# A graph network's edge phase: edge features of two neighbouring tiles turned in one transpose, first-layer weights split into outward and inward less outward

**Profile.** How to read it: one execution, slowest core, us unless ns; L and a number is a source line. 1 busy time by engine, 2 the same in 40 slices (tenths; PEclk the granted TensorE clock), 3 DMA queues, 4 the chain that set the end, 5 groups by cost and what they waited for, 6 DMA issues and landing times. The chain is left out here.

```text
span 4754.5 us, 120189 instructions
## 1 busy us (share of the span) xinstructions
PE 4241.1 (89%) x35383; PEld 3563.0 (75%) x35383; DVE 3738.6 (79%) x14871; ACT 3025.4 (64%) x6323; POOL 3786.9 (80%) x2349
## 2 busy tenths in 40 slices
PE   4588889999999999999999999999999999999965
PEld 3366668887778888778887878887788788888753
DVE  7466678877788888888888878888888888888865
ACT  5688886666666666666666766666666665555222
POOL 5388888888888888888888888888888888888860
PEclk8799999999999999999999999999999999999987
DMA  7788787777677777777767777767777776667567
GB/s 276 251 149 149 147 161 137 132 134 130 122 145 134 135 131 128 142 133 134 133 131 136 137 128 137 135 123 147 133 129 135 129 141 117 119 114 122 78 132 253
DMA packets 1081823, 674.89 MB, mean 142 GB/s; under 512 B 732592, under 2 KB 960821, under 8 KB 1078844
## 3 DMA queue, kind: packets, MB, share of 16 engines
q1 hardware_dynamic: 622520, 540.92, 41.6%
q0 software_dynamic: 331296, 79.09, 26.2%
q10 hardware_dynamic: 127370, 47.16, 4.0%
HBM read 493.24 MB, written 173.48 MB: 140 GB/s over the span
## 5 line engine op out<-in xcount | busy, mean ns | idle before, releaser
L1421 POOL DMA_INDIRECT flow<-flow_sb,slot_u x2296 | 3696.0, 1610 | 740.2 <-issue 640.8
L1233 PE MATMUL ps_s<-tile_sb,hot 128*128 128x193 bf16 x14988 | 1510.1, 248 | 166.2 <-DVE hot L1119 109.2
L1233 PEld LDWEIGHTS ps_s<-tile_sb,hot 128*128 128x128 bf16 x14988 | 1287.3, 99 | 237.7 <-DVE hot L1119 173.9
L1119 DVE TENSOR_SCALAR hot<-count,offset 128x768 bf16<-128x768 uint16 (+5 forms) x3278 | 1089.2, 391 | 9.1 <-PE ps_s L1233 3.8
L1271 PE MATMUL ps_z<-w_second,hidden 128*128 128x128 f32 x6256 | 873.4, 283 | 98.2 <-ACT hidden L1362 97.6
L1271 PEld LDWEIGHTS ps_z<-w_second,hidden 128*128 128x128 f32 x6256 | 773.1, 194 | 126.5 <-ACT hidden L1362 124.5
L1281 PE MATMUL ps_h<-maskedT,w_edge 128*128 128x512 f32 x1564 | 831.8, 614 | 15.6 <-DVE maskedT L1127 15.1
L1127 DVE TENSOR_TENSOR maskedT<-ps_t,dir_sb 128x512 f32<-128x512 f32 x782 | 533.9, 683 | 356.0 <-PE ps_t L1291 347.8
L1362 ACT ACTIVATE hidden<-ps_h 128x512 f32<-128x512 f32 x782 | 460.3, 589 | 377.0 <-PE ps_h L1284 375.1
L1161 DVE SCALAR_TENSOR_TENSOR same<-keys_sb,col,tri 128x128 f32<-128x128 uint16 x2296 | 668.3, 344 | 13.1 <-DMA keys_sb<-row_keys 9.4
L1347 ACT ACTIVATE both<-ps_z 128x512 f32<-128x512 f32 x782 | 458.4, 586 | 343.3 <-PE ps_z L1271 336.1
(11 more groups left out here) (135 smaller groups left out, 3834.9 us busy)
## 6 DMA issues: line engine op xcount, KB each, us to landing
keys_sb<-row_keys SPq DMA_DIRECT2D x574, 256.0 KB
edges_sb<-in_edge_attr SPq DMA_DIRECT2D x782, 128.0 KB
order_sb<-order_keys SPq DMA_DIRECT2D x208, 256.0 KB
dir_sb<-dir_rows SPq DMA_DIRECT2D x1564, 32.0 KB
stash<-in_order ACTq DMA_DIRECT2D x208, 196.0 KB
tile_sb<-stash SPq DMA_DIRECT2D x104, 392.0 KB
flow<-flow_sb,slot_u POOLq DMA_INDIRECT x2296
keys_sb<-row_keys SPq DMA_DIRECT2D x208, 128.0 KB
```

The source lines that it names most:

```text
L1119: nc.vector.tensor_scalar(hot[:, u % HOT, needed], keep["count"][:, needed], offset[:, c % 2, at:at + 1], None, ALU.is_equal).then_inc(hot ...
L1233: last = nc.tensor.matmul(ps_s[:, q % 3, side * SPAN:(side + 1) * SPAN], hot[:, u % HOT, b * P:(b + 1) * P], tile_sb[:, unit["lot"] % FIN, ...
L1421: pool.indirect_dma_start(out=tables[c], out_offset=bass.IndirectOffsetOnAxis(ap=slot_u[:, k % FLOWS, t:t + 1], axis=0), in_=flow_sb[:, k ...
```

**Old kernel.**

- time, median of 3: 4752.52 us
- profiled execution: its own time / its span: 4756.57 us / 4754.5 us
- TensorE products busy: 4241.1 us (89%)
- TensorE weight loads busy: 3563.0 us (75%)
- VectorE busy: 3738.6 us (79%)
- ScalarE busy: 3025.4 us (64%)
- GpSimd busy: 3786.9 us (80%)
- granted TensorE clock, mean: 0.973

**Task.**

```python
h = jnp.maximum(_layernorm(x, axis=-1), 0.0)
edge_in  = jnp.concatenate([h[col], edge_attr], axis=1)                     # 400000 x 128
flow_out = segment_sum(_mlp2(edge_in, Wo1, bo1, Wo2, bo2) * (row < col), row)
flow_in  = segment_sum(_mlp2(edge_in, Wi1, bi1, Wi2, bi2) * (row > col), row)
x = x + _mlp2(jnp.concatenate([flow_in, flow_out], axis=1), Wn1, bn1, Wn2, bn2)
```

**Change tried.** The 512 edges' features are transposed straight from the loaded buffer, two tiles (2 x 64 columns) in one 128x128 transpose, so there are two transposes for each group, not four, and `ps_t` has 256 columns. VectorE makes `maskedT`'s upper 64 partitions (features times "inward" mask) in two instructions of 64 partitions x 256; after it ScalarE copies the plain features into the lower 64, also in two. The first layer's weights become outward below and inward less outward above (`w_split`). `paired` goes, and one mask row is kept for each group, broadcast to 128 partitions, instead of two.

```diff
@@ prepare, ScalarE
-                for d, (scale, bias) in enumerate(((-1.0, 1.0), (1.0, 0.0))):
-                    act.activation(dirs[:, b, d, :].rearrange("q (t p) -> q p t", t=TILES),
-                                   out_r[:, b, :].rearrange("q (p t) -> q p t", t=TILES),
-                                   ACT.Copy, scale=scale, bias=bias).then_inc(dirs_made, 1)
+                act.activation(dirs[:, b, :].rearrange("q (t p) -> q t p", t=TILES),
+                               out_r[:, b, :].rearrange("q (p t) -> q t p", t=TILES),
+                               ACT.Copy, scale=-1.0, bias=1.0).then_inc(dirs_made, 1)
@@ prepare, VectorE
+                nc.vector.tensor_tensor(keep["w_split"][FEAT:P, :], keep["w_split"][FEAT:P, :],
+                                        keep["w_edge"][FEAT:P, :], ALU.subtract)
@@ edge phase
+        def by_tile(row, odd):
+            return row.rearrange("f (u o e) -> f u o e", u=2, e=P)[:, :, odd, :]
@@ edge phase, SyncE
-                    sp.wait_ge(paired_made, i - 3)
+                    sp.wait_ge(transposed, i - 3)
...
-                for d in range(2):
-                    sp.dma_start(dir_sb[d * FEAT:(d + 1) * FEAT, r, :],
-                                 dir_rows[group:group + 1, d * GROUP:(d + 1) * GROUP]
-                                 .to_broadcast([FEAT, GROUP])).then_inc(keys_in[r], 16)
+                sp.dma_start(dir_sb[:, r, :], dir_rows[group:group + 1, :].to_broadcast([P, GROUP])
+                             ).then_inc(keys_in[r], 16)
@@ edge phase, VectorE
-                nc.vector.tensor_tensor(maskedT[:, n % 2, :], ps_t[:], dir_sb[:, n % 4, :],
-                                        ALU.mult).then_inc(maskedT_made, 1)
+                for odd in range(2):
+                    came = slice(odd * FEAT, (odd + 1) * FEAT)
+                    last = nc.vector.tensor_tensor(
+                        by_tile(maskedT[FEAT:P, n % 2, :], odd),
+                        ps_t[came, :].rearrange("f (u e) -> f u e", e=P),
+                        by_tile(dir_sb[came, n % 4, :], odd), ALU.mult)
+                last.then_inc(maskedT_made, 1)
@@ edge phase, TensorE
                     pe.wait_ge(maskedT_made, b + 1)
+                    pe.wait_ge(plain_made, b + 1)
...
-                    nc.tensor.matmul(ps_h[:], keep["w_edge"][:], maskedT[:, b % 2, :], start=True, stop=False)
+                    nc.tensor.matmul(ps_h[:], keep["w_split"][:], maskedT[:, b % 2, :], start=True, stop=False)
...
-                    pe.wait_ge(paired_made, a + 1)
+                    pe.wait_ge(edges_in[a % 4], turns(a))
                     if a >= 1:
-                        pe.wait_ge(maskedT_made, a)
-                    for t in range(TILES):
+                        pe.wait_ge(plain_made, a)
+                    for u in range(2):
                         last = nc.tensor.transpose(
-                            ps_t[:, t * P:(t + 1) * P],
-                            paired[:, a % PAIREDS, t, :, :].rearrange("p d f -> p (d f)"), ident[:])
+                            ps_t[:, u * P:(u + 1) * P],
+                            edges_sb[:, a % 4, 2 * u:2 * u + 2, :].rearrange("p t f -> p (t f)"), ident[:])
@@ edge phase, ScalarE
-            def pair(n):
-                act.wait_ge(edges_in[n % 4], turns(n))
-                if n >= PAIREDS:
-                    act.wait_ge(transposed, n - PAIREDS + 1)
-                act.activation(paired[:, n % PAIREDS, :, :, :], edges_sb[:, n % 4, :, :].unsqueeze(2)
-                               .to_broadcast([P, TILES, 2, FEAT]), ACT.Copy).then_inc(paired_made, 1)
-            pair(0)
+            def plain(n):
+                act.wait_ge(transposed, n + 1)
+                act.wait_ge(maskedT_made, n + 1)
+                for odd in range(2):
+                    last = act.activation(by_tile(maskedT[0:FEAT, n % 2, :], odd),
+                                          ps_t[odd * FEAT:(odd + 1) * FEAT, :]
+                                          .rearrange("f (u e) -> f u e", e=P), ACT.Copy)
+                last.then_inc(plain_made, 1)
             for i in range(N + 5):
                 a, b, c, d, e = (i - k for k in range(5))
-                if plan.at(i + 1):
-                    pair(i + 1)
+                if plan.at(b):
+                    plain(b)
```

More of the change, by code:

```diff
@@ L53 @@
 SAMES = 5
-PAIREDS = 2
 BOTHS = 3
@@ L246, in gnn_kernel @@
     row_keys = dram("row_keys", (sh.blocks * P, 2 * GROUP), U16)
-    dir_rows = dram("dir_rows", (sh.blocks * P, 2 * GROUP), U8)
+    dir_rows = dram("dir_rows", (sh.blocks * P, GROUP), U8)
     order_keys = dram("order_keys", (sh.sorted_blocks * P, GROUP))
@@ L267, in gnn_kernel @@
             "w_edge": sb("w_edge", [P, HID]),
+            "w_split": sb("w_split", [P, HID]),
             "w_second": sb("w_second", [P, 2 * FEAT]),
@@ L385, in prepare @@
         rows_u = dst_i[:].bitcast(U16).rearrange("q b (k e) -> q b k e", k=2)
-        dirs_from = sums.shape[1] - 2 * NB * GROUP // (4 * FEAT)
+        dirs_from = sums.shape[1] - NB * GROUP // (4 * FEAT)
         dirs = sums[:, dirs_from:, :].rearrange("p j f -> p (j f)").bitcast(U8).rearrange(
-            "p (b k e) -> p b k e", k=2, e=GROUP)
+            "p (b e) -> p b e", e=GROUP)
         assert dirs_from >= 82 + SORTED * TILES // FEAT
@@ L466, in prepare @@
         block = ctx.enter_context(nc.Block())
-        N_WEIGHTS = 14
+        N_WEIGHTS = 16
         N_CONST = 9
@@ L526, in _ @@
                                  rows_u.rearrange("q b k e -> q b (k e)")).then_inc(rows_stored, 16)
-                    sp.wait_ge(dirs_made, 2 * NB)
-                    sp.dma_start(dir_rows.rearrange("(b q) k -> q b k", q=P),
-                                 dirs.rearrange("q b k e -> q b (k e)")).then_inc(rows_stored, 16)
+                    sp.wait_ge(dirs_made, NB)
+                    sp.dma_start(dir_rows.rearrange("(b q) e -> q b e", q=P), dirs).then_inc(rows_stored, 16)
             clear_tables(sp, keep["zeros"], pieces, tables_zeroed, EARLY + PER_STEP * steps, len(pieces))
@@ L591, in _ @@
                 (keep["w_edge"][0:FEAT, :], Wi1[FEAT:2 * FEAT, :]), (keep["w_edge"][FEAT:P, :], Wo1[FEAT:2 * FEAT, :]),
+                (keep["w_split"][0:FEAT, :], Wo1[FEAT:2 * FEAT, :]), (keep["w_split"][FEAT:P, :], Wi1[FEAT:2 * FEAT, :]),
                 (keep["w_second"][:, 0:FEAT], Wi2), (keep["w_second"][:, FEAT:2 * FEAT], Wo2),
@@ L925, in edge_phase @@
         col = sb("col", [P, 4, 2 * TILES])
-        paired = sb("paired", [P, PAIREDS, TILES, 2, FEAT])
         onehot = sb("onehot", [P, 2, GROUP], BF16)
@@ L951, in edge_phase @@
         found_all = sb("found_all", [1, 1])
-        ps_t = ps("ps_t", [P, 512])
+        ps_t = ps("ps_t", [P, 2 * P])
         ps_h = ps("ps_h", [P, 512])
@@ L966, in edge_phase @@
         col_made = sem("col_made")
-        paired_made = sem("paired_made")
+        plain_made = sem("plain_made")
         onehot_made = sem("onehot_made")
@@ L1151, in _ @@
                 if front:
-                    dve.wait_ge(keys_in[r], 3 * turns(i))
+                    dve.wait_ge(keys_in[r], 2 * turns(i))
                     if plan.scatters(i):
@@ L1312, in _ @@
             pe.wait_ge(maskedT_made, N)
+            pe.wait_ge(plain_made, N)
             nc.tensor.transpose(ps_t[0:1, 0:P], found1[:], ident[:]).then_inc(found_tr, 1)
```

**After the run.** Change in run time: +6.1%.

The kernel after the change takes 5043.01 us (median of 4 runs, 5039.9 to 5047.76) against 4751.93 us before in the same comparison: a ratio of 1.0614, 95% interval 1.0595 to 1.0632. It is slower by 291 us. The profiled execution has a span of 5041.1 us at a mean granted TensorE clock of 0.962, against 4754.5 us at 0.973.

What follows compares the result with a forecast made beforehand. GpSimd's indirect DMAs were taken as the limit: 2296 at 1.92 us, 4400 of 4752 us. Stalls of 310 to 420 us less 172 saved, 140 to 250, fit the 304 us room, so 4752 us, range 4732 to 4815.

Steps and rivals of the forecast that it cites:

- GpSimd sets the pace, so the saved transposes are worth little: Edge phase: 261 indirect DMAs in 500 us, one each 1.92 us, hold back the other engines; the change leaves them alone.
- 0.22 us of TensorE for each group: TensorE's transposes: four move it on by 0.44 us, so removing two is worth 0.22 us a group.
- the 172 forecast: TensorE's transposes: total saving in us from removing two of four, 0.22 us for each of 782 groups.
- Stalls of 1.5 to 2 us, once at each of 208 sorted groups, 310 to 420 us: TensorE's first-layer product: begins that much later after each sorted group, waiting for ScalarE's plain copies; total 310 to 420 us.
- Against a room of 304 us in which the pipeline is held by the ring: VectorE's ring wait, 304 us, taken to absorb 140 to 250 us of new TensorE time, so GpSimd stays the limit.
- The rival given: TensorE can use only 150 of 304 us; stalls 374 less 172 less 150 leave 52 us, near 4805; slower: chance 0.35.

**Why the prediction was wrong.**

The forecast was no change, 4752 us with 4732 to 4815 us as the range. The kernel took 5043 us, slower by 6.1%, far outside.

**Main cause of the measured outcome.** TensorE's first-layer product now waits for ScalarE, whose instructions run in a fixed order. For a group whose messages are put in order (208 of the 782, "sorted"), that order puts the plain copies behind the eviction of the ordered messages and behind two Sign instructions, which compute the order. TensorE's idle time ahead of that product went from 15.6 to 474.1 us. With one wait for ScalarE's copy added to the kernel before, and no work changed, it took 5001 us, 248 us of the 291. With the Sign instructions moved behind the copies in the changed kernel, it took 4756 us; the same move in the kernel before left it at 4758, so it is no gain of its own.

**GpSimd sets the pace, so the saved transposes are worth little: right.** With two of four transposes of each group left out of the kernel before (half of the edge features with them) and nothing added, it took 4751.6 us.

**0.22 us of TensorE for each group: right.** After the change two transposes move TensorE on by 0.23 us, before four took 0.44. The transposes' own busy time fell by 158 us (472.8 to 314.5), near the 172 forecast, but TensorE's as a whole by only 54.7 us, as other instructions got longer: the first-layer product took 636 ns where it had taken 614, and the products that sum a tile's messages were busy 615.2 us where they had been 576.6. A lower granted clock in a part of the phase is one reason, but not all of it: between 2000 and 3000 us, where the clock is 0.99 in both kernels, the first-layer product took 621 ns, before 609.

**Stalls of 1.5 to 2 us, once at each of 208 sorted groups, 310 to 420 us: right in kind, too small in the sum and wrong in the count.** They were 474 us, at 376 of the 782 positions, 1.26 us each. A sorted group has two pairs of Sign instructions, in two successive positions, so it delays the copies more than once: 301 of the 376 stalled positions have a pair of them right ahead of the copies. In 277 of these (383 us) ScalarE went from the Signs to the copies without a pause, on average 3.1 us after the mask was ready. In 83 of the 376 (86 us) ScalarE stood idle and began its copies 0.1 us after VectorE's mask, so there the mask came last; the forecast had not put that in. Moving the Signs behind the copies took 296 us off. Of the 178 us then left, about 115 us stood where the copies waited for the mask and 60 us where they waited for the eviction of ordered messages. Some of the stall replaced other waits of TensorE: the idle time ahead of the second-layer product fell by 71 us, ahead of the products that sum the sorted messages by 27 us (166.2 to 139.1).

**"Against a room of 304 us in which the pipeline is held by the ring": this step failed.** 304 us is what one engine, VectorE, waited for the ring of seven message buffers that GpSimd's DMAs free. The forecast took it as time that TensorE could lose. It is this step and not the size of the stalls that breaks the sum: the measured 474 us less the forecast 172 is 302, still inside 304, and would have meant no change. The room has to be looked for in TensorE's own idle time: in the middle of the phase, 2000 to 3000 us, it was busy 948.2 of 1000 us before the change, and from 250 to 4400 us it stood idle for 283 us in all, less than the 458 us that the change added ahead of the product. The window before (its columns are window, length, then busy us and count of TensorE, weight loads, VectorE, ScalarE and GpSimd, clock, DMA share, GB/s):

```profile
2000.00:3000.00 1000.00, 948.21 (x8143) 802.93 (x8142) 823.16 (x3401) 673.98 (x1450) 841.24 (x522) 0.99 0.72 134
```

What gave way in the end was 117 us of TensorE's other idle time and 55 us of its busy time. Nor was VectorE's wait left over when TensorE stalled: the transposes stand behind the stalled product and VectorE's mask behind the transposes. Ahead of the mask VectorE waited 347.8 us for transposes before and 669.1 us after, and for the ring 304.3 and 0.1 us: the wait that was read as room turned into the same length of another wait. GpSimd then waited 470.0 us for ScalarE's messages, before 39.9; the limit moved from GpSimd to a loop of ScalarE and TensorE. The product waits for the copies, ScalarE's activation of the hidden values waits for the product (321.9 us in total), and the next copies stand behind that activation; at a smaller part of the positions the loop runs through the transposes and the mask. This loop is read from the trace, no run isolates it. Two runs show how much room there was: with the Signs moved in the changed kernel a wait of 178 us ahead of the product (with 113 us less TensorE work than before the change) cost nothing that can be told from the scatter (4756 us); with the one wait added to the kernel before, 370 us of it (with all the work) cost 248.

**The rival given was this one, with its size too small.** The forecast named a pipeline that falls behind GpSimd as the strongest way to be slower and priced it at 4805 us, 52 us of loss, from stalls of 374 us, 172 us of saved transposes and 150 us of room. TensorE's own account of the two profiles is: 458 us more idle ahead of the first-layer product, 117 us less idle elsewhere, 55 us less busy, together the 287 us between the spans. Against that the rival had its stalls 84 us too small and its savings and room together 150 us too large.

**What it did not foresee at all: the first 750 us of the edge phase.** Between 250 and 1000 us a position went from 4.97 to 5.77 us, against 5.59 to 5.88 later. 121 of the 287 us between the spans were lost in this stretch. From 250 to 650 us TensorE has no products that sum the sorted messages, so its own work in a position is shorter and, it seems, its wait for ScalarE longer: 81.3 us at some 70 positions, 1.16 us each, against 290.9 us at 510 positions, 0.57 us each, between 1000 and 4000 us. TensorE's granted clock fell as well in this stretch: 0.99 before, 0.92 after. From a busy 413.94 of 500 us (250 to 750 us) TensorE went to 359.98, and the clock to 0.89, a mix of its two levels, 1.2 and 2.4 GHz, where it had been at the higher nearly throughout.

**What to carry to other kernels.**

A wait for an engine that runs its work in a fixed order is a wait for everything ahead of it in that order. Before giving an engine one link of the chain that the fullest engine runs through, put its program beside the timeline and see what stands in front; here the place of the Sign instructions in ScalarE's order was worth 287 us, and the transposes saved were worth nothing.

Time that one engine waits for the limiting engine is not room for another. Room is read from the engine that the new wait will stop, and from what stands behind it; and work taken off an engine that isn't the limit, as the two transposes, only lengthens someone's wait.

**What the runs showed of the hardware.**

The mask's product from PSUM took 683 ns for 512 elements and 423 ns for 256 on 64 partitions (415 ns on 128), so half the partitions saved no time and splitting cost about 0.16 us a group. The Trainium skill, page "VectorE: DVE Perf Modes", section "The TRN2 errata", gives (N + 151) / 0.96 ns for an fp32 add of two tensors with N elements. By that an estimate for 512 and 256 elements is 691 and 424 ns; this case's product, one operand of which comes from PSUM, took 8 and 1 ns less.

The added wait made TensorE's own work longer as well. With that wait alone in the kernel before, its 35,383 instructions stayed as they were, and their busy time rose from 4241.1 to 4295.4 us, at a mean granted clock of 0.969 against 0.973; between 250 and 750 us the clock was 0.92. After the change it was 0.89 there, and with the Sign instructions moved in the changed kernel 0.98. How much of the time the clock took by itself, no run separates.

GpSimd was the limit with a busy share of 80% on the page of the profile, below TensorE's 89%. Its indirect DMAs came 0.30 us apart, which the profile calls issue: 1.61 us busy and 1.92 us from one to the next. The Trainium skill, page "Perfetto Trace Analysis", section "Identifying the Most-Contended Engine", takes the busy share of GpSimd as a fair measure of how near it is to its limit; here it showed 84% (420.77 of 500 us) from 2000 to 2500 us, and leaving out two of four transposes changed neither its 522 DMAs in 1000 us nor the kernel's time. So the measurement decides, and the share has to be read together with the gaps.
